# A four-layer graph network on one core: layer 2's scatter-adds over two accumulator tables in turn instead of five

## What was changed

`NACC` goes from 5 to 2. Two tables are declared, zeroed, loaded and added up; the scatter of slot j goes to table j modulo 2 and is issued once that of slot j-2 has landed. The index into the list of tables is now taken from `j` rather than from `q`; the two name the same table, as ten is a multiple of two.

```diff
-NACC = 5
+NACC = 2
...
-            for k, dst in enumerate([T1, T2, ACC1, ACC1B, H[:, :, :]]):
+            for k, dst in enumerate([T1, T2]):
                 sp.dma_start(dst, acc_dram[k][0:NPAD, :].rearrange("(t p) f -> p t f", p=P)).then_inc(ev("acc_loaded"), 16)
...
                 pool.wait_ge(ev("l2_sum_copied"), j + 3)
                 if j >= NACC:
                     pool.wait_ge(landed[(j - NACC) % RING], base + ((j - NACC) // RING + 1) * 16)
-                pool.indirect_dma_start(acc_dram[q % NACC][:, :],
+                pool.indirect_dma_start(acc_dram[j % NACC][:, :],
                                         bass.IndirectOffsetOnAxis(ap=SCI[:, j:j + 1], axis=0),
                                         GR[:, q, :], None, compute_op=ALU.add).then_inc(landed[q], 16)
...
             v.wait_ge(ev("acc_loaded"), 16 * NACC)
-            for part in (T2, ACC1, ACC1B, H[:, :, :]):
+            for part in (T2,):
                 link(tt(T1, T1, part, ALU.add))
```

## What the kernel has to compute

```python
# x: (3125, 128); src, dst: (103125,), sorted by dst; type: (103125,) in 0..49
row, col = src, dst
deg = segment_sum(ones, row, n)
norm = rsqrt(deg)[row] * rsqrt(deg)[col]
h_j = x[col]
hj_b = comps[type][:, :, None] * h_j[:, None, :]          # 4 bases
msg = einsum('ebd,bdf->ef', hj_b, bases) * alpha[type] * norm[:, None]
x = layernorm(x + segment_sum(msg, row, n))               # summed by source node
```

## Baseline

| what | value |
|---|---|
| time, median of 3 | 5404.62 us |
| profiled execution's own time | 5410.65 us |
| its span | 5408.8 us |
| granted TensorE clock, mean | 0.724 |
| busy PE, DVE, ACT, POOL | 3943.0, 3725.9, 2000.5, 3791.5 us |
| zero stores, first issue | 1413.98 us |
| layer 1's gathers begin | 1421.03 us |
| layer 2's scatters, first and last start | 2574.2 and 4108.6 us |
| line 484's share of the ended-last chain, POOL and DMA | 5% and 13% |

### Its profile

One profiled execution on the slowest core, in us unless ns is written; L12 is line 12 of the kernel. 1 busy time (PEld: TensorE's weight loads), 2 busy tenths in 40 slices (PEclk: granted clock), 3 DMA queues, 4 the chain that ended last, 5 costly groups with the idle time before them and its releaser, 6 DMA issues.

```text
span 5408.8 us, 123946 instructions
## 1 busy us (share of the span) xinstructions
PE 3943.0 (73%) x24114; PEld 2967.4 (55%) x24118; DVE 3725.9 (69%) x13435; ACT 2000.5 (37%) x6684; POOL 3791.5 (70%) x3352
## 2 busy tenths in 40 slices
PE   3666199995477777774777777777772788888884
PEld 3666188885355555553555555555552455555553
DVE  6888988888555555556655555555554799999896
ACT  1333022221111111112656656665662355555553
POOL 4666877772377777772888888888883577777771
PEclk6555555555555555556988888988886899999997
DMA  5777266662333333330344444444443455555551
GB/s 128 213 215 215 63 190 194 194 194 63 108 79 79 78 78 78 78 79 24 34 36 36 36 36 35 35 35 35 36 35 75 133 141 140 140 140 140 139 140 42
DMA packets 396081, 536.73 MB, mean 99 GB/s; under 512 B 86434, under 2 KB 273900, under 8 KB 396001
## 3 DMA queue, kind: packets, MB, share of 16 engines
q0 software_dynamic: 213152, 301.19, 29.5%
q1 hardware_dynamic: 134897, 125.62, 7.8%
q10 hardware_dynamic: 47952, 109.14, 6.8%
HBM read 408.63 MB, written 127.00 MB: 99 GB/s over the span
## 4 chain that ended last, share of the span: by engine, by line
POOL 21%; DMA 20%; issue 18%; PE 17%; DVE 13%; ACTq 5%; ACT 4%; SPq 1%; DVEq 1%; POOLq 0%
POOL ACCB L475 14%; DMA acc_dram<-GR,ARENA 13%; PE WIDE L633 7%; POOL acc_dram L484 5%; DMA ARENA<-p_dram,SRCI 4%; ACTq L345 3%; PE WIDE L742 2%; DVE ARENA L1054 2%; DVE T L1054 2%; POOL ARENA L501 2%; ACT ACCB L830 2%; PE WIDE L724 2%; DVE ARENA L1610 1%; PE WIDE L788 1%; ACTq L864 1%
## 5 line engine op out<-in xcount | busy, mean ns | idle before, releaser
L484 POOL DMA_INDIRECT acc_dram<-GR,ARENA x830 | 1283.2, 1546 | 348.8 <-ACT GR L830 223.5
L467 POOL DMA_INDIRECT GR<-h_dram,SRCI x830 | 869.1, 1047 | 337.1 <-issue 237.4
L501 POOL DMA_INDIRECT ARENA<-p_dram,SRCI x830 | 819.7, 988 | 302.3 <-issue 179.8
L475 POOL DMA_INDIRECT ACCB<-h_dram,SRCI x830 | 793.3, 956 | 275.6 <-issue 252.4
L671 PE MATMUL WIDE<-ACCB 128*128 128x128 f32 x1660 | 611.2, 487 | 284.9 <-DMA ACCB<-h_dram,SRCI 217.1
L830 ACT ACTIVATE ACCB<-WIDE (+2 forms) x1667 | 641.8, 385 | 386.3 <-PE WIDE L801 328.5
L742 PE MATMUL WIDE<-ACCB 128*128 128x128 f32 x3320 | 594.8, 309 | 234.6 <-issue 234.6
L742 PEld LDWEIGHTS WIDE<-ACCB 128*128 128x128 f32 x3320 | 539.4, 220 | 389.8 <-issue 282.5
L788 PE MATMUL WIDE<-W1es,GR 128*128 128x320 f32 x1660 | 627.7, 461 | 125.8 <-DVE ARENA L1054 108.3
L1518 DVE SCALAR_TENSOR_TENSOR ACCB<-WIDE,ARENA,ACCB 128x128 f32<-128x128 f32 x1660 | 567.8, 351 | 180.3 <-ACT ACCB L962 159.9
L1058 DVE TENSOR_SCALAR ACCB<-iotab,DLC 128x128 f32<-128x128 bf16 (+1 forms) x1665 | 420.5, 287 | 303.9 <-PE WIDE L671 303.2
(11 more groups left out here) (325 smaller groups left out, 6800.7 us busy)
## 6 DMA issues: line engine op xcount, KB each, us to landing
T<-pairs_dram ACTq DMA_DIRECT2D x167, 320.0 KB
g_dram<-GR SPq DMA_DIRECT2D x166, 320.0 KB
ACCB<-g_dram ACTq DMA_DIRECT2D x166, 320.0 KB
ARENA<-src_rows_dram SPq DMA_DIRECT2D x166, 160.0 KB, 3.1
GR<-h_dram,SRCI POOLq DMA_INDIRECT x830
ACCB<-h_dram,SRCI POOLq DMA_INDIRECT x830, 2.6
acc_dram<-GR,ARENA POOLq DMA_INDIRECT x830
GR<-in_attr SPq DMA_DIRECT2D x830, 16.0 KB
```

Source lines behind the costliest of these rows:

```text
L467: pool.indirect_dma_start(GR[:, q, :], None, h_dram[:, :], row_of(j)).then_inc(landed[q], 16)
L475: pool.indirect_dma_start(GX[:, q, :], None, h_dram[:, :], row_of(j)).then_inc(l1_landed[q], 16)
L484: pool.indirect_dma_start(acc_dram[q % NACC][:, :], bass.IndirectOffsetOnAxis(ap=SCI[:, j:j + 1], axis=0), GR[:, q, :], None, compute_op=A ...
L501: pool.indirect_dma_start(HC3[:, j % RING3, :], None, p_dram[:, :], bass.IndirectOffsetOnAxis(ap=SRCI[:, j:j + 1], axis=0)).then_inc(lande ...
```

## A guess before measuring

The prediction took GpSimd to set layer 2's pace at about 1.85 us a slot, the new wait mostly hidden. From 5404.6 us it took 19.0, 10.5 and 11.2 us and added 4 us: 5368 us, range 5356 to 5400 us.

## Timing with the edit

New time over old: 1.0207, so slower.

| | before | after |
|---|---|---|
| time, median of four executions each | 5404.72 us (5401.33 to 5413.27) | 5517.48 us (5515.32 to 5522.34) |
| ratio | 1 | 1.0207, 95% interval 1.019 to 1.0225 |
| profiled span | 5408.8 us | 5517.5 us |
| first gather of layer 1, start | 1421.03 us | 1414.73 us |
| scatters of layer 2, first and last start | 2574.2, 4108.6 us | 2557.4, 4245.2 us |

A forecast was written before the change was run, and what follows sets the result against it.

The forecast's parts named there:

- GpSimd sets the pace of layer 2: Layer 2's loop: a scatter takes 1.54 us, the next starts 0.30 us behind it, about 1.85 us for each of 830 slots.
- A scatter lands 3.3 us after its start: Layer 2's loop: a scatter has landed 3.32 us after its start, 3.48 us among the slow ones.
- 0.30 us from the landing to the next start: Layer 2's loop: 3.32 us landing plus 0.30 us make 3.62 us, under 3.70 us, so the wait mostly ends before GpSimd is free.
- The cost of the loop: Layer 2's loop: only late landings show, at 0.08 us each; 4 us allowed over the loop, as an estimate.
- The rival named in the prediction: Layer 2's loop: landing 3.55 us plus 0.30 us, 1.925 us a slot, 62 us more, 5426 us; chance of slower 0.12.
- a margin of 0.08 us: Layer 2's loop: 3.62 us for landing and restart against 3.70 us for two slots; the prediction called this margin thin.
- The edges: Behind layer 2 and between layers 0 and 1: savings from fewer loads, additions and zero stores, 41 us won.
- 19.0 us of loading: Behind layer 2: the second table's load is there at 4124.0 us, where the fifth's let VectorE start at 4143.0 us.
- 10.5 us of additions: Behind layer 2: three of VectorE's additions go, at 3.50 us each.
- 11.2 us of idle early in layer 1: Layer 1: three zero stores less let its first load start sooner; GpSimd's 11.48 us idle shrinks to the usual 0.30 us.

## Review

### Why the prediction was wrong

5368 us were predicted, in a range of 5356 to 5400 us, with a chance of 0.12 for a slower kernel; 5517.48 us were measured. The main cause is that in layer 2's loop, 830 slots with one scatter each, a scatter now starts 0.73 us behind the landing that it waits for (the moment at which an earlier scatter's semaphore is complete), so that a pair of slots takes 4.07 us in the mean instead of 3.70 us, and the loop 1687.8 us instead of 1534.4 us: 153 us more.

- *GpSimd sets the pace of layer 2, 1.85 us a slot.* Right: 1.54 us for a scatter and 0.30 us between two.
- *A scatter lands 3.3 us after its start, with two tables as with five.* Right. The median is 3.29 us before and 3.28 us after, and 3.28 us with a single table.
- *0.30 us from the landing to the next start, so 3.62 us for two slots, under the 3.70 us at hand.* This step failed. The 0.30 us is the gap between two scatters whose waits were long satisfied; it says nothing of a wait that ends just now. With five tables GpSimd's queue had passed each wait for a landing about 6.0 us before the scatter started, so its cost was hidden. With two tables it shows: 3.28 + 0.73 is 4.01 us for two slots. That is 0.31 us over the 3.70 us at hand, and 415 pairs make about 129 us of the 153 us. Some 20 us of the rest lie in 24 gaps of 0.8 to 2.4 us (each counted by what it has over the usual 0.47 us), which the long lead of the queue covers with five tables (no gap there is over 0.31 us). With a single table the long restarts fall on the same 24 slots, so they hang on the place in GpSimd's queue; their cause stays open.
- *The cost of the loop: 4 us.* It measured 153 us. The rival named in the prediction, landing and wait together longer than two slots, is what happened. But it was priced at 3.85 us for two slots and 62 us, with the landing grown to 3.55 us and the restart left at 0.30 us, where the landing stayed at 3.28 us and the restart was 0.73 us; and its chance was far too small for a margin of 0.08 us.
- *The edges: 19.0 us of loading, 10.5 us of additions, 11.2 us of idle early in layer 1.* Right in kind, and nearly in size. From the last scatter to the first addition 34.5 us became 17.3 us (17.2 us; the second load took 12.6 us and not 10.6 us), three additions went (10.5 us), and from layer 1's first gather to layer 2's first scatter 1153.2 us became 1142.7 us (10.5 us): 38 us against 40.7 us forecast. With the shorter wait alone and all five tables kept, the kernel took 5566.24 us against 5412.48 us; that is 154 us slower, and the change is 41 us better than that, give or take 13 us.

The trace of the kernel before had one place that showed the price. The loop's first scatter waits for ScalarE's first copy with a separate wait instruction of GpSimd's queue (rows of ScalarE and of GpSimd):

```profile
2573.15 0.28 ACT L830 ACTIVATE GR<-WIDE 128x128 f32<-128x128 f32 x1 [2.15 <-PE WIDE L742]
2574.24 1.62 POOL L484 DMA_INDIRECT acc_dram<-GR,ARENA  x1 [96.11 <-ACT GR L830]
```

The copy ends at 2573.43 us and the scatter starts 0.81 us later, although GpSimd had been idle for 96.11 us. It is a single restart, and behind a copy instead of a landing; but 3.32 us for a landing and 0.81 us make 4.13 us for two slots, well over the 3.70 us at hand.

What the 0.73 us is made of, the runs show in part. The compiled kernel attaches one of the two waits ahead of a scatter to the DMA instruction, the one written first, and makes the other a separate instruction of GpSimd's queue. The change leaves the landing, the wait that ends last, on the separate one. With two tables and the two waits exchanged in the source the kernel took 5375.05 us (ratio 0.9933, interval 0.9917 to 0.995), 37 us faster than the kernel before, which took 5412.48 us beside it: the landing is then waited for by the DMA instruction itself, the shortest distance from landing to start is 0.26 us, two slots fit into 3.70 us, and the loop takes 1536.9 us. That is the loop that the prediction had summed: 0.9933 of the 5404.7 us before is 5368 us. With three tables and the waits as they were it took 5382.61 us (ratio 0.9946, interval 0.993 to 0.9963), since 4.02 us is well within the 5.55 us of three slots. What GpSimd's queue does in the 0.7 us between the end of the separate wait and the start of the DMA instruction stays open.

The Trainium skill, in "DMA: Bandwidth & Descriptors", section "Anatomy of one DMA — SWDGE (gpsimd) path", says that DMA engines do not wait on semaphores and that any such wait happens on the issuing sequencer before dispatch. This case's trace agrees with the place: the wait is seen in GpSimd's queue, ahead of the scatter. The same section's table puts the sequencer's dispatch at about 50 ns; as an estimate by that figure, a landing and the next start would take 3.28 + 0.05 = 3.33 us, less than the 3.70 us of two slots, and the wait would have cost nothing. The traces here show 0.73 us behind a separate wait and 0.26 us behind an attached one, and the measurement decides.

### What to carry to other kernels

The gap between back-to-back instructions is not the time from a semaphore to a start: a queue that runs ahead hides the latter, and it comes out when the wait becomes the last thing to end. Before a ring or a set of buffers is cut down, take landing plus real restart time from a place where the engine had to wait (here the loop's first scatter, 0.81 us behind the copy it waited for), and leave more margin than a few hundredths of a microsecond. Of several waits ahead of an instruction, look which one is attached to it, and let that be the one that ends last: exchanging two lines took the kernel with two tables from 2.1% slower to 0.7% faster. Take away no more buffers than the distance allows: three tables made the kernel 29 us faster, with 1.5 us to spare in each wait.

### What the runs showed of the hardware

- A DMA instruction of GpSimd starts 0.73 us behind a landing that a separate wait instruction ahead of it waited for, and as little as 0.26 us behind one that it waits for itself (with two tables in both). Exchanging the two waits moved the ratio to the kernel before from 1.0207 to 0.9933.
- The restart behind a separate wait is longer, 1.38 to 2.65 us, at 24 of the 830 slots, and these are the same slots with one table and with two.
- GpSimd's queue passes waits ahead of the work where it can: 6.0 us, more than three scatters, ahead of the last scatter when this waits for the one five slots back, and 0.7 us when it waits for the one two slots back.
- An adding scatter of 128 rows of 512 bytes lands 3.28 to 3.29 us after its start (medians) whether it goes to one table, two, three or five in turn; in the first 1.54 us of this GpSimd itself is busy with it. The Trainium skill, in "DMA: Bandwidth & Descriptors", section "Rules for kernel authors", asks to wait for an earlier accumulating DMA's semaphore before the same bytes are accessed again. No run here leaves this wait out; with one table it makes a slot 4.04 us long.
